# Attention scores from stacked bf16 parts: one pass over 98 rows a head, or two passes over 64 rows for two heads on row halves

### Which function is being tuned?

```python
q = jnp.einsum('btd,mdhk->mbhtk', n1, mha_wq) + mha_bq[:, None, :, None, :]
kk = jnp.einsum('btd,mdhk->mbhtk', n1, mha_wk) + mha_bk[:, None, :, None, :]
v = jnp.einsum('btd,mdhk->mbhtk', n1, mha_wv) + mha_bv[:, None, :, None, :]
scores = jnp.einsum('mbhtk,mbhsk->mbhts', q, kk) / jnp.sqrt(jnp.float32(KD))
attn = jax.nn.softmax(scores, axis=-1)
ctx = jnp.einsum('mbhts,mbhsk->mbthk', attn, v)
mha_out = jnp.einsum('mbthk,mhkd->mbtd', ctx, mha_wo) + mha_bo[:, None, None, :]
x = x + jnp.einsum('mbtd,bm->btd', mha_out, mha_probs)
```

### What was edited?

The six stacked products are cut in two groups of four and two. The four products of high and mid parts (64 rows) form pass 0; the two products with a low part, and the rows of the maximum, form pass 1. Of two neighbouring heads one stands on partitions 0 to 63 and the other on 64 to 127, each with its own bank. A score of two heads is now four matmuls of 64 rows by 512 columns (two passes on each half) where it was two of 98 rows. A maximum of two heads is two matmuls of 64 rows (pass 0 alone) where it was two of 96 rows. The exponentials and the reductions stay as they were, one for each head and tile; each two heads' maxima are now issued together, every second slot has a pair of scores, and one DMA instead of two sends the rows of four heads. A small copy on VectorE (`mxx`) is added ahead of the transpose of the maxima. All tables of slots are new, and the warm-up at the start is six matmuls of 512 columns in place of four of 256. In the core of the diff shown here the slot tables and the way the first sequence's q and k are rearranged on chip (`pick`) are left out.

```diff
-    KROWS = len(TERMS_K) * KD
+    HALF = P // 2
+    MAIN = HALF // KD
+    PARTS = ((0, 1), (0, 2))
+    ROWS = slice(2, P, P // 4)
+    PAIRS = QUAD // 2
+    UNITS = PAIRS * NT
+    HP = HC // 2
...
-        kst = sb("kst", [P, M * H, S], BF16)
-        qst = sb("qst", [P, M * H, S], BF16)
+        kst = sb("kst", [P, 2, M * H // 2, S], BF16)
+        qst = sb("qst", [P, 2, M * H // 2, S], BF16)
...
+        mx = sb("mx", [P, NQ, 2, PAIRS, NT])
+        mxx = sb("mxx", [P, 2, 2, UNITS])
+        mrow = sb("mrow", [2 * TILES, 2, P], BF16)
...
         CARRY, MADE = 9, 118
-        VALUES, COPY, TURN = 1, 3, 7
+        VALUES, COPY, TURN = 0, 3, 7
...
         for plan in (FIRST, MIDDLE, LAST):
-            assert len(plan["AHEAD"]) == SLOTS and sum(map(int, plan["AHEAD"])) == SLOTS
+            assert len(plan["AHEAD"]) == SLOTS and sum(map(int, plan["AHEAD"])) == SLOTS // 2
...
-                return now + 1
+                return now + (2 if kind == "score" and which[-1] % 2 else 1)
             plan = FIRST if period == 0 else LAST if period == B - 1 else MIDDLE
...
+            def warm_clock(n):
+
+                for _ in range(n):
+                    e.matmul(psum[:, VB, 0:4 * P], identR, identR.unsqueeze(1).to_broadcast([P, 4, P]), start=True,
+                             stop=True)
+
...
             def maximum(b, qq, j, t):
-                h, m = qq * QUAD + j, qq * QUAD // H
+                h, m = qq * QUAD + 2 * j, qq * QUAD // H
                 if j == 0 and t == 0:
                     for which in range(2 if b or h >= HC else 0):
                         e.wait_ge(*loaded(which, m, qq * QUAD % H // HC, b))
                 if b == 0 and h < HC and t == 0:
                     for which in range(2):
-                        e.wait_ge(uses["pick", which, h].free, uses["pick", which, h].n)
-                u = take("max", b, qq, j, t)
-                e.matmul(psum[:, u.bank, :], qst[0:KROWS, h, t * P:(t + 1) * P], kst[0:KROWS, h, :], start=True,
-                         stop=True).then_inc(u.full, 1)
+                        for i in range(2):
+                            w = uses["pick", which, h // 2, i]
+                            e.wait_ge(w.free, w.n)
+                for par, u in enumerate([take("max", b, qq, j, t, par) for par in range(2)]):
+                    own = slice(HALF * par, HALF * (par + 1))
+                    e.matmul(psum[:, u.bank, :], qst[own, 0, h // 2, t * P:(t + 1) * P],
+                             kst[own, 0, h // 2, :], start=True, stop=True).then_inc(u.full, 1)
 
             def max_rows(b, qq):
                 u = take("rows", b, qq)
-                w = uses["max", b, qq, QUAD - 1, NT - 1]
-                e.wait_ge(w.free, w.n)
-                src = mx[:, qq * QUAD:(qq + 1) * QUAD, :].rearrange("p h t -> p (h t)")
-                transpose(psum[0:TILES, u.bank, 0:P], src, P).then_inc(u.full, 1)
+                e.wait_ge(maxima_in, b * NQ + qq + 1)
+                transpose(psum[0:2 * TILES, u.bank, 0:P], mxx[:].rearrange("p a r u -> p (a r u)"), P).then_inc(u.full, 1)
 
             def score(b, qq, g, j):
-                h, q_ = qq * QUAD + j, b * NQ + qq
+                h, q_ = qq * QUAD + 2 * j, b * NQ + qq
                 if g == 0 and j == 0:
-                    e.wait_ge(rows_in[q_ % 2], 32 * (q_ // 2 + 1))
-                u = take("score", b, qq, g, j)
-                e.matmul(psum[:, u.bank, :], kst[0:KROWS + 2, h, g * P:(g + 1) * P], qst[0:KROWS + 2, h, :], start=True,
-                         stop=True).then_inc(u.full, 1)
+                    e.wait_ge(rows_in[q_ % 2], 16 * (q_ // 2 + 1))
+                us = [take("score", b, qq, g, 2 * j + par) for par in range(2)]
+                for i in range(2):
+                    for par, u in enumerate(us):
+                        own = slice(HALF * par, HALF * (par + 1))
+                        ins = e.matmul(psum[:, u.bank, :], kst[own, i, h // 2, g * P:(g + 1) * P],
+                                       qst[own, i, h // 2, :], start=i == 0, stop=i == 1)
+                        if i:
+                            ins.then_inc(u.full, 1)
 
             def values(b, qq, g):
                 q_ = b * NQ + qq
...
             e.wait_ge(vec_setup, 1)
-            keep_clock(4)
+            warm_clock(6)
...
             max_rows(0, 0)
             behind_maxima(a, first)
-            e.wait_ge(ones_in, 16 * 3)
+            e.wait_ge(ones_in, 16)
             for b, behind, ahead, plan in periods():
                 turns = rows_at(plan, LATER)
...
                             clock[0] = b * SLOTS + slot
-                            score(b, qq, g, j)
+                            if j % 2 == 0:
+                                score(b, qq, g, j // 2)
                             for over, q2, j2, t2 in ahead_of(plan, slot):
...
@@ -1406,19 +1427,26 @@
                                                scalar=gate_of(b)[:, k:k + 1], in1=acc_of(b)[:, t, :], op0=ALU.mult, op1=ALU.add).then_inc(u.free, 1)
 
             def maximum(b, qq, j, t):
-                u = uses["max", b, qq, j, t]
-                e.wait_ge(u.full, u.n)
-                e.tensor_reduce(mx[:, qq * QUAD + j, t:t + 1], psum[:, u.bank, :], AX, ALU.max).then_inc(u.free, 1)
+                for par in range(2):
+                    u = uses["max", b, qq, j, t, par]
+                    e.wait_ge(u.full, u.n)
+                    e.tensor_reduce(mx[:, qq, par, j, t:t + 1], psum[:, u.bank, :], AX, ALU.max).then_inc(u.free, 1)
+                if j == PAIRS - 1 and t == NT - 1:
+                    e.wait_ge(u.free, u.n)
+                    src = mx[:, qq].rearrange("p r h t -> p r (h t)")
+                    e.tensor_copy(mxx[:], src.unsqueeze(2).to_broadcast([P, 2, 2, UNITS])).then_inc(maxima_in, 1)
 
             def max_rows(b, qq):
                 u, q_ = uses["rows", b, qq], b * NQ + qq
-                src = psum[0:TILES, u.bank, 0:P]
+                src = psum[0:2 * TILES, u.bank, 0:P]
                 e.wait_ge(u.full, u.n)
+                if q_ == 0:
+                    e.wait_ge(ones_in, 16)
                 if q_ > 1:
-                    e.wait_ge(rows_in[q_ % 2], 32 * (q_ // 2))
-                e.tensor_scalar(mrow[:, q_ % 2, 0, :], src, -1.0, None, ALU.mult).then_inc(row_high, 1)
+                    e.wait_ge(rows_in[q_ % 2], 16 * (q_ // 2))
+                e.tensor_copy(mrow[:, q_ % 2, :], src).then_inc(row_high, 1)
                 e.wait_ge(row_high, q_ + 1)
-                e.scalar_tensor_tensor(out=mrow[:, q_ % 2, 1, :], in0=src, scalar=-1.0, in1=mrow[:, q_ % 2, 0, :],
+                e.scalar_tensor_tensor(out=mrow[:, q_ % 2, :], in0=mrow[:, q_ % 2, :], scalar=low[:], in1=src,
                                        op0=ALU.mult, op1=ALU.subtract).then_inc(u.free, 1)
 
             def context(b, qq):
...
-            e.memset(kst[KROWS:KROWS + 2, 0:HC, :], 1.0).then_inc(ones, 1)
+            e.memset(mrow[:], 1.0).then_inc(ones, 1)
+            e.memset(kst[:, 1], 0.0).then_inc(ones, 1)
             e.wait_ge(consts, 1)
...
             e.memset(vst[:, :, :, KD:KD + 1], 1.0).then_inc(consts, 1)
+            e.memset(qst[:, 1], 0.0)
             e.memset(chosen, 0.0).then_inc(choice_made, 1)
...
-                            e.dma_start((kst, qst)[which][i * KD:(i + 1) * KD, heads, :], parts[:, n % 2, j, :]
+                    for k in range(len(TERMS[which])):
+                        if TERMS[which][k] == j:
+                            e.dma_start((kst, qst)[which][k % MAIN:P:MAIN, k // MAIN, p0:p0 + HP, :], parts[:, n % 2, j, :]
                                         ).then_inc(stacked[which][m][c], 16)
 
             def load_ctx(b):
...
                 e.wait_ge(u.free, u.n)
-                for r in range(2):
-                    e.dma_start(qst[KROWS + r:KROWS + r + 1, qq * QUAD:(qq + 1) * QUAD, :], mrow[:, q_ % 2, r, :]
-                                ).then_inc(rows_in[q_ % 2], 16)
+                e.dma_start(qst[ROWS, 1, qq * PAIRS:(qq + 1) * PAIRS, :], mrow[:, q_ % 2, :]).then_inc(rows_in[q_ % 2], 16)
```

More of the change, by code:

```diff
@@ L57, in until, with hold @@
         return self.latest[k].until if self.latest[k] is not None else -1000
+    def hold(self, k, n, until, at=None):
+        at = k if at is None else at
+        self.taken += 1
+        self.order[k] = self.taken
+        self.latest[k] = Use(k, n, self.full[at], self.free[at], self.latest[k], until)
+        return self.latest[k]
     def take(self, name, until):
@@ L63, in take @@
         self.counts[k] += 1
[L64 to L68, removed]
+        self.uses[name] = self.hold(k, self.counts[k], until)
+        return self.uses[name]
 class Steps:
@@ new lines, in build @@
+            DVE_A=slots(-8, "bn0:0 bn1:0 bn2:0 bn3:0 var:0 qn0:0 qn1:0 qn2:0 qn3:7 fa:8 lf:4 F:3 g:4 G M:3 cols:3 "
[3 rows of a table added]
+            DVE_C={},
+            DVE_S=slots(-1, "s3:12 s4 s5:10 s6 s7"),
```

(134 more changed lines are left out.)

122 lines of the change are left out of this document (54 added, 68 removed), and 12 rows, old and new, of the table DVE_A.

### What did one profiled run look like?

The page is one execution under the profiler, slowest core; times in us unless marked ns, Lnnn a source line. Parts: engine busy times, 40 slices in busy tenths (PEclk is TensorE's granted clock), DMA queues, the critical chain, the costliest instruction groups (busy, mean ns, idle before and its releaser), DMA issues. The chain is left out here.

```text
span 1406.2 us, 22227 instructions
## 1 busy us (share of the span) xinstructions
PE 1380.4 (98%) x7666; PEld 714.5 (51%) x7666; DVE 1074.6 (76%) x2299; ACT 911.4 (65%) x1708; POOL 361.0 (26%) x351
## 2 busy tenths in 40 slices
PE   8999999999999999999999999999999999999989
PEld 6644445554455544456445654555445555354456
DVE  6789878977698777986879777897779868688631
ACT  3367567756667667776577666775676765657751
POOL 7422341302313223113322034132132222221000
PEclk9999999999999999999999999999999999999999
DMA  4065075321744136530662308441174415352002
GB/s 118 17 79 89 2 79 88 67 55 31 105 62 78 59 44 105 86 55 31 85 96 54 69 16 106 76 76 61 28 109 77 75 31 62 46 69 54 21 12 90
DMA packets 92307, 90.15 MB, mean 64 GB/s; under 512 B 16482, under 2 KB 87266, under 8 KB 91294
## 3 DMA queue, kind: packets, MB, share of 16 engines
q1 hardware_dynamic: 92196, 88.73, 38.1%
HBM read 35.05 MB, written 4.25 MB: 28 GB/s over the span
## 5 line engine op out<-in xcount | busy, mean ns | idle before, releaser
L1710 ACT ACTIVATE prob<-psum 128x512 f32<-128x512 f32 x1024 | 560.6, 600 | 317.9 <-PE psum L910 217.2
L1411 DVE TENSOR_REDUCE mx<-psum 128x1 f32<-128x512 f32 x1024 | 640.6, 681 | 77.8 <-PE psum L880 75.3
L895 PE MATMUL psum<-qst,kst 98*128 98x512 bf16 x1024 | 340.7, 382 | 2.3 <-DMA qst<-mrow 1.3
L880 PE MATMUL psum<-kst,qst 96*128 96x512 bf16 x1024 | 305.1, 381 | 5.5 <-DVE resid L1283 2.2
L910 PE MATMUL psum<-prob,vst 128*17 128x512 f32 x2048 | 246.6, 598 | 0.4 <-ACT prob L1710 0.2
L895 PEld LDWEIGHTS psum<-qst,kst 98*128 98x128 bf16 x1024 | 94.9, 98 | 202.8 <-issue 136.5
L880 PEld LDWEIGHTS psum<-kst,qst 96*128 96x128 bf16 x1024 | 97.5, 97 | 127.7 <-ACT prob L1710 17.1
L1861 POOL CAST parts<-resid 128x512 bf16<-128x512 f32 x64 | 39.4, 616 | 404.0 <-DVE resid L1283 404.0
L910 PEld LDWEIGHTS psum<-prob,vst 128*17 128x17 f32 x2048 | 46.7, 96 | 128.8 <-issue 109.8
L867 PE MATMUL psum<-w,cxT 128*128 128x256 f32 x448 | 105.1, 381 | 0.0
L848 PE MATMUL psum<-n2T,x 128*128 128x512 f32 x224 | 102.0, 592 | 0.0
(11 more groups left out here) (244 smaller groups left out, 1708.3 us busy)
## 6 DMA issues: line engine op xcount, KB each, us to landing
kst<-parts SPq DMA_DIRECT2D x186, 128.0 KB, 4.6
qst<-parts SPq DMA_DIRECT2D x186, 128.0 KB, 5.5
cmat<-G_dram SPq DMA_DIRECT2D x7, 1024.0 KB, 4.7
x<-in_L_ffn_fw SPq DMA_DIRECT2D x14, 512.0 KB, 3.6
w<-in_L_ffn_fw SPq DMA_DIRECT2D x14, 512.0 KB, 4.1
xbuf<-in_x SPq DMA_DIRECT2D x8, 512.0 KB, 5.2
kin<-in_ctx SPq DMA_DIRECT2D x8, 512.0 KB, 4.5
out<-acc SPq DMA_DIRECT2D x7, 512.0 KB, 3.9
```

The costliest lines, as they stand in the source:

```text
L880: e.matmul(psum[:, u.bank, :], qst[0:KROWS, h, t * P:(t + 1) * P], kst[0:KROWS, h, :], start=True, stop=True).then_inc(u.full, 1)
L895: e.matmul(psum[:, u.bank, :], kst[0:KROWS + 2, h, g * P:(g + 1) * P], qst[0:KROWS + 2, h, :], start=True, stop=True).then_inc(u.full, 1)
L1411: e.tensor_reduce(mx[:, qq * QUAD + j, t:t + 1], psum[:, u.bank, :], AX, ALU.max).then_inc(u.free, 1)
L1710: e.activation(prob[:, g % 2, j, :], psum[:, u.bank, :], ACT.Exp).then_inc(u.free, 1)
```

### How long did it take before?

| | before |
|---|---|
| time, median of 3 (lowest to highest) | 1408.23 us (1405.15 to 1408.82) |
| the profiled execution's own time, and its span | 1407.98 us, 1406.2 us |
| PE busy | 1380.4 us (98%) |
| VectorE (DVE) busy | 1074.6 us (76%) |
| ScalarE (ACT) busy | 911.4 us (65%) |
| GpSimd (POOL) busy | 361.0 us (26%) |
| score matmuls, 1024 | 340.7 us busy |
| matmuls for the maxima, 1024 | 305.1 us busy |
| reductions of the maxima, 1024 | 640.6 us busy, 681 ns each |
| exponentials, 1024 | 560.6 us busy, 600 ns each |

### Did it help?

Run time stayed within half a per cent, down by 0.46%.

The changed kernel took 1400.95 us (median of 10 runs, 1398.95 to 1402.54) beside 1407.2 us of the kernel before on the same chip: a ratio of 0.9954, with a 95% interval from 0.9941 to 0.9968. It is faster, by half a per cent, where 53 us (3.8%) had been forecast.

What follows compares the result with a forecast made beforehand. The prediction took PE to bound the kernel where the change acts. From 1408 us it took 111 for the maxima, added 55 for changes of shape and 3 for waits, and predicted 1355 us, between 1318 and 1392.

Steps and rivals of the forecast that it cites:

- PE is the engine that counts: Amid the run, PE bounds the kernel: busy 159.80 of 160 us, against VectorE 127.85 and ScalarE 109.06.
- Two matmuls on the two row halves cost as much as one: Maxima and scores on PE: a pair costs about 0.22 us; maxima save 111 us, scores gain nothing.
- The strongest rival: 64-row bf16 matmuls of 512 columns do not overlap: 1024 more score matmuls, near 1630 us; any slower end had 0.08.
- Changes of shape give back 55 us: PE going to row halves and back: 350 to 400 new round trips at 0.15 us, about 55 us lost.
- Three us for waits: In the steady stretch, VectorE near 130 of 150 us may cost PE a few waits: 3 us added.

### Why was the prediction right about the direction and wrong about the size?

The forecast was 1355 us, between 1318 and 1392; measured were 1400.95 us against 1407.2 before. It summed a saving of 111 us on the maxima, 55 us of cost for changes of shape, and 3 us for waits.

**PE is the engine that counts: right.** In the stretch from 560 to 720 us it was busy 159.80 of 160 us before and 158.61 after.

**Two matmuls on the two row halves cost as much as one, so the maxima save 111 us and the scores nothing: right.** In the trace after, a pair of maxima holds PE for 0.22 us, and the whole of them 110.1 us where it was 220.2. The scores stand at 220.2 us for 221.2. The strongest rival, that the halves do not overlap (1630 us), did not happen, not even with the passes issued head by head (1400.11 us).

**Changes of shape give back 55 us: the mechanism right, the size too small, by two errors that partly cancel.** I had counted 350 to 400 new round trips at 0.15 us. In the order of the matmuls the changes rise from 319 to 836, which is 259 round trips (364 to 842, or 239, if the rare small shapes count as shapes of their own). A single change costs 0.148 us on average: 0.095 in which PE runs empty, and then the first load of weights, which cannot run ahead across a change, 0.105 for f32 and 0.012 for bf16 weights. I had read only the first part, from a lone score that held PE 0.31 us instead of 0.22 ahead of half-height f32 matmuls. The second stood right behind it: I spread the 1.98 us of those 32 half-height matmuls over all of them as 0.062 each, when it was 16 pairs of 0.111 us and 0.2 us for entering and leaving. In all the changes cost 67 us more than before, 12 more than I allowed.

**Three us for waits: wrong, and the largest error of the sum.** This is the step that failed. Waits, with the time at half the clock, rose by 33 us. About 12 of them lie before the first score, 9 in the first sequence's period, and 13 in the six periods in the middle (2 us in each); these are worked out from the distances between PE's starts. I had looked at the steady stretch alone, and not at the start, where the rows that the new layout clears by GpSimd (10.5 us of clearing where 4.0 had been) delay the first normalization by 4.6 us, and where PE, having waited 3.3 us for the maxima, goes on at half its clock, which cost 2.6 us (from the transpose of the maxima to the first score 9.98 us passed, and 7.43 with VectorE's reductions halved, where the clock stayed full). With that clearing cut to 5.4 us the kernel took 1394.79 us, 6.2 less. With VectorE's reductions halved it took 1390.33 us, 10.6 less than the changed kernel, 7.3 of them before the end of the first period; the half clock ahead of the first score was gone with them.

With 30 us more of waits, 12 more for the changes, 2 for the other matmuls and 1 less saved, the forecast of 1355 us comes to 1400, and 1400.95 were measured.

**The main cause of the small gain** is the change of shape. The halves save PE 110 us and make it change between half-height, full-height and four-column-group work (the products with the values, four heads at once) 772 times where the trace before has 318; that costs 67 us, six tenths of the saving (both numbers from the distances between the starts of PE's matmuls). The run that shows the cost by itself is the kernel before with its maxima cut to 64 rows, one head at a time: as many matmuls of the same width, nothing overlapped, nothing saved, 904 more changes, and 96 us more (1503.88 us beside 1408.24), where 102 had been expected. Of the 96 us I put some 10 to a lower mean clock of that run (0.983 to 0.991 beside 0.991 to 0.996), an estimate; the rest, some 86 us, is the changes less the waits that they hide. Another 33 us went into waits, 12 of them at the start. What remains is a gain of 6 us. No run took the changes out of the changed kernel, so its 67 us are cast up from the trace, with prices that the timeline of the run on the kernel before shows again (0.32 us for a lone matmul ahead of a change, 0.22 without one). What the 13 us of waits in the middle periods each hang on was not separated further than that halved reductions take 4 of them away.

### What carries over to other kernels?

Packing two short matmuls on row halves pays 0.215 us for each pair of 512 columns, and here each entry into the halves and each exit from them cost 0.1 to 0.2 us; count the entries in the order of the program before you count the saving, and let several pairs follow each other. An engine that is busy all the time by its records can still be losing time between them: read the distances between starts, group by group, and cast them up over the whole span. And a layout with new rows to be cleared has its price at the start, where the engine that clears may be the one that the first result waits for; clear zeros in f32 words rather than in bf16.

### What did the hardware show that I had not expected?

- The load of the first weights is not run ahead across a change of shape, and so an f32 full-height matmul of 256 columns behind the halves lasts 484 ns instead of 379.
- The order in which the two halves' matmuls stand in the program did not matter: head by head, 1400.11 us, and the records show the halves side by side. The Trainium skill says on the page "TensorE: Matmul & The Clock Gate", under "The mechanism" of packing small matmuls, that matmuls keep the order of the program; these records do not show the order of the source, and in this case the measurement decides. Whether the order changes in PE or ahead of it, no run here shows.
- A small VectorE instruction on SBUF (line 1015, 128x4 f32) that started amid GpSimd's two clearings lasted 4.32 us, to 12.68 us, and the second clearing ended at 12.66; with the short clearings it lasted 0.17 us, as in the kernel before; in both it started after they had ended. The Trainium skill says on the page "Advanced Engine Details and Errata", under "VectorE Performance Modes", that VectorE's second port is shared with GpSimd, and that GpSimd's instructions and those of VectorE that use both ports can block each other. The trace fits that; whether this instruction used both ports, no run here shows.
- GpSimd's clearing goes by elements and not by bytes: 8192 bf16 took 6.98 us, the same bytes as 4096 f32 took 3.57 us.
- PE fell to the level of 1.2 GHz (granted clock 0.50 from 81 to 86 us) behind a stretch from 76 to 81 us in which it was busy 1.67 us and waited 3.3 us for the maxima; the kernel before, which waited 1.7 us at that place, kept 1.00, and so did the changed kernel with halved reductions, which waited 1.64.
- A PE that is busy by its records can fall to 1.2 GHz too. With the maxima on 64 rows in the kernel before, and 904 more changes of shape, the granted clock was 0.52 from 813 to 827 us, behind a stretch from 800 to 813 in which PE was busy 13.00 of 13 us at 1.00.
